# State space stage: the gate branch inside the loop over pairs

### Which function is being tuned?

```python
def _L3_attn_ref(x, in_proj_w, conv_w, conv_b, x_proj_w, dt_proj_w, dt_proj_b, A_log, D, C_proj_w, out_proj_w):
    xz = x @ in_proj_w.T
    x_in, z = jnp.split(xz, 2, axis=-1)                  # 256 inner channels each
    xc = ...                                             # causal convolution of x_in, 4 taps, + conv_b
    ssm = xc @ x_proj_w.T
    dt_r, Bm, _Cm = jnp.split(ssm, [DT_RANK, DT_RANK + D_STATE], axis=-1)
    delta = jax.nn.softplus(dt_r @ dt_proj_w.T + dt_proj_b)
    delta = jnp.clip(delta, 0.001, 0.1)
    A = -jnp.exp(A_log)
    A_bar = jnp.exp(delta * A)
    A_safe = jnp.where(jnp.abs(A) > 1e-08, A, jnp.ones_like(A))
    B_bar = (A_bar - 1.0) / A_safe * Bm
    # h_t = A_bar_t * h_(t-1) + B_bar_t, along the sequence
    y = jnp.einsum('lbn,dn->bld', hs, C_proj_w)
    y = y + xc * D
    out = y * jax.nn.silu(z) @ out_proj_w.T
    return out
```

### Which lines change?

The gate's products and SiLUs leave the part ahead of the loop. In step n of the loop, after the output of pair n-3, TensorE now computes the two products of pair n, one in delta's bank `dl` and one in B's bank `bm`, each after the bank's last reader. ScalarE applies SiLU to both after the second convolution's copy. `SZ` has three buffers of one pair. Delta's product waits for the SiLUs that read its bank.

```diff
-        SZ = m.sb("SZ", [P, H2, NT * P])
+        SZ = m.sb("SZ", [P, 3, H2, W2])
...
         def _(pe):
...
-            for n in range(NZ):
-                if due(count := n - 1):
-                    pe.wait_ge(z_ready, count)
-                c, g = n % H2, n // H2
-                nc.tensor.matmul(xc_ps[:, n % 2, :], w["in"][:, DI + c * P:DI + (c + 1) * P], xT_in[:, g * 512:(g + 1) * 512],
-                                 start=True, stop=True).then_inc(z_done, 1)
             pe.wait_ge(taps_ready, 1)
-            pe.wait_ge(z_ready, NZ)
...
                     pe.wait_ge(xc_ready, 2 * i + 2)
+                    pe.wait_ge(z_ready, 2 * i + 2)
...
                     mm.then_inc(out_done, 1)
+                if n < NPAIR:
+                    if n == 0:
+                        pe.wait_ge(fold_ready, 1)
+                    for c, bank in enumerate((dl, bm)):
+                        if due(count := n):
+                            pe.wait_ge((pre_ready, bm_ready)[c], count)
+                        nc.tensor.matmul(bank[:, :], w["in"][:, DI + c * P:DI + (c + 1) * P], xT_in[:, n * W2:(n + 1) * W2],
+                                         start=True, stop=True).then_inc(z_done, 1)
...
         def _(act_eng):
             act_eng.wait_ge(w_sem, w_count)
-            for n in range(NZ):
-                c, g = n % H2, n // H2
-                act_eng.wait_ge(z_done, n + 1)
-                nc.scalar.activation(SZ[:, c, g * 512:(g + 1) * 512], xc_ps[:, n % 2, :], ACT.Silu).then_inc(z_ready, 1)
...
                     convolved(2 * n + 1)
+                if n < NPAIR:
+                    for c, bank in enumerate((dl, bm)):
+                        act_eng.wait_ge(z_done, 2 * n + c + 1)
+                        if due(count := n - 2):
+                            act_eng.wait_ge(yz_ready, count)
+                        nc.scalar.activation(SZ[:, n % 3, c, :], bank[:, :], ACT.Silu).then_inc(z_ready, 1)
...
                     dve.wait_ge(yy_ready, (i + 1) * H2)
+                    dve.wait_ge(z_ready, (i + 1) * H2)
                     if due(count := i - 1):
                         dve.wait_ge(out_done, count)
-                    nc.vector.tensor_tensor(YZ[:, q, :, :], yy[:, :, :], SZ[:, :, i * W2:(i + 1) * W2], ALU.mult).then_inc(yz_ready, 1)
+                    nc.vector.tensor_tensor(YZ[:, q, :, :], yy[:, :, :], SZ[:, i % 3, :, :], ALU.mult).then_inc(yz_ready, 1)
```

More of the change, by code:

```diff
@@ L2185, in state_space_layer @@
         block = ctx.enter_context(nc.Block())
-        NZ = NT * P // 512 * H2
         @block.tensor
```

### What does the profiler show before the change?

The page is one execution under the profiler, slowest core; times in us unless marked ns, Lnnn a source line. Parts: engine busy times, 40 slices in busy tenths (PEclk is TensorE's granted clock), DMA queues, the critical chain, the costliest instruction groups (busy, mean ns, idle before and its releaser), DMA issues. The chain is left out here.

```text
span 2068.8 us, 39931 instructions
## 1 busy us (share of the span) xinstructions
PE 1760.4 (85%) x14208; PEld 1263.8 (61%) x14208; DVE 1073.8 (52%) x3392; ACT 864.0 (42%) x1849; POOL 857.6 (41%) x1273
## 2 busy tenths in 40 slices
PE   6999999999979899999998009994678965897698
PEld 4666766666657577777777007883465643665476
DVE  4766676766636555555553202335674341343554
ACT  3656666666625343434342003333652324442221
POOL 1444443444425444444443573446555453024032
PEclk9999999999979899999998559996777986997799
DMA  7000000000030000000001112213300220000000
GB/s 284 1 2 1 1 1 2 1 1 2 1 129 0 1 2 2 2 2 2 2 2 3 35 59 59 59 44 97 113 2 29 77 81 0 0 1 1 0 21 21
DMA packets 56744, 59.18 MB, mean 29 GB/s; under 512 B 20786, under 2 KB 50771, under 8 KB 55523
## 3 DMA queue, kind: packets, MB, share of 16 engines
q1 hardware_dynamic: 48898, 40.45, 6.4%
q0 software_dynamic: 6656, 13.74, 2.0%
q10 hardware_dynamic: 1008, 2.56, 0.3%
HBM read 40.90 MB, written 23.28 MB: 31 GB/s over the span
## 5 line engine op out<-in xcount | busy, mean ns | idle before, releaser
L1554 POOL TENSOR_TENSOR att_E<-att_E,att_rec 128x256 f32<-128x256 f32 x128 | 78.6, 614 | 333.7 <-DVE att_rec L1475 333.7
L1447 DVE CUSTOM_DVE_ANT_0 att_E<-att_S,later_keys 128x128 f32<-128x128 f32 (+1 forms) x512 | 152.3, 354 | 93.9 <-PE att_S L1345 89.8
L1518 ACT ACTIVATE att_E<-att_E,att_mx 128x128 f32<-128x128 f32 (+1 forms) x512 | 189.3, 443 | 5.2 <-DVE att_mx L1447 5.2
L1134 DVE TENSOR_TENSOR ffn_H<-ffn_up_ps,ffn_G 128x704 f32<-128x704 f32 (+1 forms) x72 | 56.9, 791 | 248.2 <-ACT ffn_G L1023 242.4
L1511 ACT ACTIVATE att_PT<-att_T 128x768 f32<-128x768 f32 x128 | 103.8, 811 | 171.9 <-PE att_T L1355 171.9
L1201 POOL DMA_INDIRECT back<-ffn_YS,ffn_XG x112 | 107.5, 960 | 144.4 <-DVE ffn_YS L1149 126.7
L1849 POOL TENSOR_TENSOR att_E<-att_E,att_mx 128x512 f32<-128x512 f32 x64 | 66.8, 1043 | 176.2 <-DVE att_mx L1758 174.3
L954 PE MATMUL ffn_up_ps<-w_f_up,ffn_XGT 128*128 x368 | 131.9, 498 | 3.8 <-DVE ffn_H L1134 2.6
L1555 POOL TENSOR_TENSOR att_E<-att_E,att_rec 128x512 f32<-128x512 f32 x128 | 133.3, 1041 | 0.0
L1023 ACT ACTIVATE ffn_G<-ffn_up_ps 128x704 f32<-128x704 f32 (+1 forms) x72 | 48.8, 677 | 176.6 <-PE ffn_up_ps L954 176.6
L1466 DVE COPY att_QK<-att_pj 128x512 f32<-128x512 f32 x128 | 88.5, 691 | 62.4 <-PE att_pj L1382 62.4
(11 more groups left out here) (346 smaller groups left out, 4195.5 us busy)
## 6 DMA issues: line engine op xcount, KB each, us to landing
ffn_XG<-rows SPq DMA_DIRECT2D x112, 65.0 KB, 1.8
ffn_XS<-back SPq DMA_DIRECT2D x24, 256.0 KB, 5.2
rows<-in_f_pad SPq DMA_DIRECT2D x1, 4680.0 KB, 28.6
w_f_up<-in_f_up SPq DMA_DIRECT2D x1, 2816.0 KB, 11.7
rows<-in_f_pad SPq DMA_DIRECT2D x1, 2600.0 KB, 35.4
w_f_up<-in_f_up SPq DMA_DIRECT2D x1, 2304.0 KB, 8.2
xT_a<-in_xT SPq DMA_DIRECT2D x1, 2048.0 KB, 10.8
x_tok<-in_x_tok SPq DMA_DIRECT2D x1, 2048.0 KB, 15.2
```

The source lines that it names most:

```text
L1447: nc.vector.tensor_tensor_reduce(E[:, g % NE, h, cols], S[:, h, cols], hidden, 1.0, 3e38, ALU.add, ALU.min, mx[:, g % 2, h, q:q + 1]).then ...
L1518: ex = nc.scalar.activation(e, e, ACT.Exp, bias=mx[:, g % 2, h, q:q + 1], scale=-1.0)
```

### How long did it take before?

| what | value |
| --- | --- |
| median time (3 runs) | 2071.56 us (2066.96 to 2076.12) |
| the profiled execution | 2070.61 us, span 2068.8 us |
| TensorE (PE) busy | 1760.4 us (85%) |
| VectorE (DVE) busy | 1073.8 us (52%) |
| ScalarE (ACT) busy | 864.0 us (42%) |
| GpSimd (POOL) busy | 857.6 us (41%) |
| mean granted TensorE clock | 0.907 of full speed |

### What was expected?

It took TensorE as nearly full in the loop, with the separate gate part wholly on the path. Terms: -18.0 + 6.2 + 2.0 - 3.4 = -13.2 us, predicting 2058.5 us, range 2052 to 2067.

### Faster or slower?

Run time went down by 0.53%.

The changed kernel takes 2060.47 us (median), 10.5 us less than the 2071.01 us of the kernel before in the same comparison: a ratio of 0.9947, with a 95% interval of 0.9929 to 0.9965. That interval stands for a gain of 7 to 15 us.

The account below looks back on a forecast made before the run.

Parts of the forecast that it names:

- The gate's part ahead of the loop: Between the stage's first product at 1735.6 us and first convolution at 1753.6: 18.0 us, all on the path, removed.
- The products given back in the loop: Gate product pairs cost 1.0 us in four steady pairs, 0.5 before them, 1.7 in the first: about 6.2 us.
- The step ahead of the steady ones: In the loop, the pair before the four steady ones: a gate product pair costs 0.5 us.
- The slow matmuls of the start: At the stage's start, the matmuls that run at a low clock become convolutions: an estimated 2 us lost.
- The clock: After the long scan waits, y took 2.71 us instead of 1.98; filling them may return some 1.7 us twice.
- the 0.5%, at which the forecast divided its chances: Whole kernel: faster by over 0.5%, chance 0.62; within 0.5%, 0.33; slower, 0.05.
- The table loads, forecast to fit: On ScalarE, two more 1.28 us loads per pair; the exponential's fits its 1.66 us wait unless it stands behind it.
- The argument against: Both loads and the SiLUs fall on each pair's recurrence: 30 us instead of 6.2, about 2082 us; no separate chance.
- The forecast's remark that TensorE idles beside the exponential's wait: In each pair, TensorE is idle while the exponential waits 1.66 us for VectorE.

### Why was the prediction right?

The main cause of the measured outcome: the gate's part ahead of the loop cost 17.8 us of the stage, most of it TensorE's own work, and the loop takes fourteen of the same sixteen products and gets no longer. From the first product of delta, which begins the chain of a pair, to the last product y, which ends it and waits for VectorE's scan, the loop lasts 117.08 us before and 117.01 us after. From start to start the fourteen products take 12.0 us of TensorE (0.86 us each); 3.3 us of that lengthen the loop, most of the rest stands where TensorE had waited for the scan, and a higher clock in two steps gives 3.38 us back. With all of the gate's work taken out of the changed kernel, the stage became only 1.65 us shorter, although one slow stretch of 3.03 us was back in its loop.

Term by term, with the sum that was forecast, 18.0 saved, 6.2 given back, 2.0 lost at the start, 3.4 won by the clock, 13.2 us in all:

- **The gate's part ahead of the loop, 18.0 us, all of it on the path.** Measured: 17.84 us, the distance by which the first convolution moved towards the stage's first matmul. With four banks in place of two, so that inside the part TensorE hardly waited for ScalarE, it still took 16.7 us. The handshake inside (each product waits for a SiLU to free its bank) was thus worth 1.3 us, or 0.55 us against another trace, in which the unchanged part took 17.25 us. So it was TensorE's work, and it had to find room elsewhere.
- **The products given back in the loop, 6.2 us.** The mechanism was right, the size too large: 1.72 us in the first step and 3.3 in the loop, 5.0 in all. Each of the four later steps, where y had waited only 0.63 us, became longer by 0.82 or 0.83 us, not 1.0. The step that failed is the reading of the room for the gate's products in these steps: it was taken from the 0.63 us of idle time that the trace shows ahead of y, which gives 1.72 - 0.63 = 1.09 us, put at about 1.0. The ends of matmuls are modelled and overlap the next start by 0.16 us, and y's own turn was 0.10 us longer after a wait (1.82 us to the convolution's start against 1.72). The room was 0.63 + 0.16 + 0.10 = 0.89 us, and 1.72 - 0.89 = 0.83 us is what was seen. The distance from start to start is what counts. The step ahead of the steady ones lost 0.4 us (0.5 forecast), and the last step of the loop won 0.36 us, which was not forecast.
- **The slow matmuls of the start, 2.0 us.** Measured: 1.89 us; the first two convolutions take 8.83 us from their start to the gate's first product, where before the same two took 6.94 us at full speed (10.37 us for three of them, less 3.43 for the third). The low clock at the start of the stage fell on the gate's products before (granted clock 0.50 over their first 4.4 us) and falls on the convolutions now (0.78 over these 8.83 us). It differs from one execution to the next: the same term is 2.47 us in the trace with a copy in place of the SiLU and 2.55 us in the one without the gate's work.
- **The clock, 3.4 us.** Measured: 3.38 us. Before, after two waits of 2.94 us for the scan, TensorE had a granted clock of 0.76 from y to the next product of delta, a mixture of its two levels of 1.2 and 2.4 GHz, and took 6.94 us; in the changed kernel, with 1.22 us of each wait left, the clock is 1.00 and the stretch takes 5.25 us. Idle products alone, put into these two waits of the kernel before, shortened its loop by the same 3.38 us. So it is the filled wait, with its higher clock, that gives this back, and it needs nothing else that the change brought. Part of the size is luck: over all traces, five of six such waits left open were followed by a lower clock and one was not, while behind all six that were filled it was 1.00. Each kernel has one trace, so how often the clock falls over many executions is not shown. The Trainium skill, "TensorE: Matmul & The Clock Gate", in the section "HAM oscillation — how this bites in real kernels", tells of a kernel whose bursts start at the lower clock after each wait, and advises to restructure the loop so that TensorE stays at the higher one. The trace agrees in the kernel before and the changed one, with 0.76 and 1.00; in the kernel without the gate's work one of two waits of 2.94 us was followed by 1.00 all the same.
- **The end of the stage, no term.** Behind the last y the changed kernel took 1.15 us longer. In six traces this end takes either 17.2 to 17.4 us, at a granted clock of 0.80, or 18.2 to 18.5, at 0.68 to 0.69. With the gate's products in the loop both occur (18.50 us, and 17.24 with a copy in place of the SiLU), and with the part ahead of the loop too (17.35 us, and 18.42 with idle products in the two waits). So it does not come from the change.

The terms as measured give -17.84 + 5.03 + 1.89 - 3.38 + 1.15 = -13.15 us. That the forecast of -13.2 met this so closely is luck: the products given back were put 1.2 us too high, and the end's 1.15 us were missing. The measured medians differ by 10.5 us, with an interval of 7 to 15; the stage's own gain of 13.15 us, 2.7 us more, lies within it, and the last layer alone varied by 6 us among six traces. That this remainder is nothing but such variation is argued, not shown: without the gate's work the median fell by 18.5 us (interval 17 to 24), while the stage in its trace was 14.8 us shorter, so there too the time outside the stage moved, and why stays open. The gain is 0.5% with an interval of 0.35 to 0.71%; on which side of the 0.5%, at which the forecast divided its chances, it lies is not settled.

**The table loads, forecast to fit.** The argument against was that two loads a pair and the SiLUs might fall on the recurrence, the chain of each pair from delta to y, for about 2082 us. They cost the loop nothing: with a copy in place of the SiLU, which needs no loads, it took the same 117.01 us. The SiLUs themselves are not on the path of the steady steps either, since TensorE waits for nothing there. Sixteen loads of 1.28 us, 20.5 us of ScalarE's time, stand in time in which it had nothing else to do. For the one ahead of the exponential the slack left was 0.36 us. The forecast's remark that TensorE idles beside the exponential's wait is wrong, though no term rests on it: before, the products of delta and B start at 1813.02 and 1814.74 us and take 1.88 us each, across the whole wait, which ends at 1815.72. The Trainium skill, "ScalarE: Activation LUTs", in "Table sets: the hidden batching unit", has the rule to do all activations of one set before those of the next, which the change breaks by spreading the SiLUs over the pairs. By the 2.66 us that the Trainium skill, "ScalarE: Activation LUTs", gives for a switch in "What ACT_TABLE_LOAD costs", an estimate for sixteen switches is 16 x 2.66 = 42.6 us of ScalarE. The trace agrees with the 1283 ns that the same section of the Trainium skill states for the load itself; the logarithm starts 1.29 us after its load starts, so the 1.38 us of drain that the Trainium skill adds did not show here, and the measurement decides.

### What carries over to other kernels?

Work that stands in a part of its own because it is convenient there can cost much less in a loop that waits on a chain across engines (here 3.3 us for 12.0 us of products): look for the engine's waits inside the loop, and price the room from the start of one instruction to the start of the next, not by the idle time shown. Look also at what runs slowly behind such a wait, since work that fills it can give back more than it takes: two idle products in each of two waits made a loop 3.4 us shorter. Before adding a second function to a loop's ScalarE, see whether the table load can start early enough: what counts is the slack ahead of the activation that waits, here 1.66 us for a load of 1.28.

### What did the runs show of the hardware?

In these traces a table load did not wait for the operands of the activation that it serves. In the changed kernel the one for the exponential started 0.02 us behind the instruction ahead of it, at 1793.83 us, where VectorE began the exponential's operand only at 1794.69; the exponential started 0.36 us after the load's end. A switch of tables, from the start of the load to the start of the logarithm behind it, took 1.29 us.

A lower clock behind a wait of a given length is not certain. Six waits of 2.94 us for the scan stood in these traces, two each in the kernel before, in the one with four banks for the gate's part and in the one without the gate's work. Behind five of them TensorE was granted 0.63 to 0.76 from y to the next product of delta, which lost 1.7 us four times and 3.0 us once; behind the sixth it was granted 1.00, and nothing was lost.
